# One-hots of the dense preparation in two half buffers, counts turned to keys by tokens once per head

**Profile.** The page is one execution under the profiler, slowest core; times in us unless marked ns, Lnnn a source line. Parts: engine busy times, 40 slices in busy tenths (PEclk is TensorE's granted clock), DMA queues, the critical chain, the costliest instruction groups (busy, mean ns, idle before and its releaser), DMA issues.

```text
span 4581.4 us, 62462 instructions
## 1 busy us (share of the span) xinstructions
PE 3830.0 (84%) x17165; PEld 2227.4 (49%) x17165; DVE 3047.5 (67%) x10688; ACT 2533.1 (55%) x6593; POOL 2873.1 (63%) x2774
## 2 busy tenths in 40 slices
PE   4698898998879987998789887988799869997656
PEld 3344445455455545554456445554555445545523
DVE  5476565248876887678757886688768872184265
ACT  1354444566646764676557664676467637775421
POOL 1177666566766676776667775767577766677600
PEclk9898898999979997998889897999799979997766
DMA  1011111122212221222112221222122212221100
GB/s 26 13 51 48 46 47 42 45 68 62 59 43 72 65 57 40 73 69 55 50 53 74 59 56 48 72 62 59 41 72 69 60 41 73 65 60 50 52 0 2
DMA packets 286870, 240.45 MB, mean 52 GB/s; under 512 B 237281, under 2 KB 237953, under 8 KB 286530
## 3 DMA queue, kind: packets, MB, share of 16 engines
q0 software_dynamic: 88064, 180.53, 14.2%
q1 hardware_dynamic: 190018, 46.55, 4.5%
q10 hardware_dynamic: 8448, 9.44, 0.7%
HBM read 235.25 MB, written 1.05 MB: 52 GB/s over the span
## 4 chain that ended last, share of the span: by engine, by line
PE 56%; DVE 26%; ACT 8%; DVEq 4%; issue 4%; POOL 1%; ACTq 0%; DMA 0%; POOLq 0%
PE bank L879 8%; PE bank L785 7%; PE bank L869 7%; DVE mwork L1840 4%; PE bank L747 4%; PE bank L735 4%; ACT rows L1165 3%; PE bank L848 3%; DVE mwork L1846 2%; PE bank L922 2%; PE bank L935 2%; PE bank L871 2%; PE bank L861 2%; DVE weight L1723 2%; PE bank L1073 2%
## 5 line engine op out<-in xcount | busy, mean ns | idle before, releaser
L675 POOL DMA_INDIRECT rows<-in_kv_table,ids_now x2752 | 2852.8, 1037 | 1391.7 <-issue 952.1
L1165 ACT ACTIVATE rows<-rows,w_ring 128x128 f32<-128x128 f32 x2752 | 870.5, 398 | 39.4 <-DMA rows<-in_kv_table,ids_now 36.9
L879 PE MATMUL bank<-weight,tab 128*128 128x512 f32 x1344 | 713.2, 614 | 0.0
L869 PE MATMUL bank<-part,pick 128*128 128x512 bf16 x2016 | 575.2, 396 | 74.3 <-ACT weight L1223 72.6
L1223 ACT ACTIVATE weight<-bank 128x512 f32<-128x512 f32 x672 | 399.6, 595 | 318.8 <-PE bank L871 316.3
L785 PEld LDWEIGHTS bank<-rows,idf 128*128 128x128 f32 x3264 | 430.6, 210 | 87.2 <-issue 52.0
L1217 ACT ACTIVATE away<-bank,away_from 128x512 bf16<-128x512 f32 x672 | 460.9, 686 | 5.1 <-PE bank L861 5.1
L785 PE MATMUL bank<-rows,idf 128*128 128x128 f32 x3264 | 440.5, 295 | 23.8 <-DVE rows L1546 21.7
L869 PEld LDWEIGHTS bank<-part,pick 128*128 128x128 bf16 x2016 | 193.2, 106 | 368.7 <-ACT weight L1223 155.8
L1840 DVE TENSOR_TENSOR_SCAN mwork<-mwork 128x512 f32<-128x512 f32 x256 | 313.6, 1225 | 23.7 <-ACT mwork L1318 0.4
L1318 ACT ACTIVATE mwork<-dt,negA 128x512 f32<-128x512 f32 x256 | 183.9, 719 | 246.3 <-DVE mwork L1840 218.4
(11 more groups left out here) (307 smaller groups left out, 6306.7 us busy)
## 6 DMA issues: line engine op xcount, KB each, us to landing
rows<-in_kv_table,ids_now POOLq DMA_INDIRECT x2752
tab<-in_kv_table SPq DMA_DIRECT2D x672, 64.0 KB
mwork<-in_W_gT ACTq DMA_DIRECT2D x8, 1024.0 KB
out<-h ACTq DMA_DIRECT2D x8, 128.0 KB, 2.0
xzg<-in_ids_by_feature SPq DMA_DIRECT2D x1, 512.0 KB, 3.6
eW<-in_L_ffn_W SPq DMA_DIRECT2D x2, 256.0 KB
wqpk<-in_L_ffn_Wq_pk SPq DMA_DIRECT2D x2, 128.0 KB
wq<-in_L_ffn_Wq SPq DMA_DIRECT2D x2, 128.0 KB
```

The costliest lines, as they stand in the source:

```text
L675: pool.indirect_dma_start(rows[:, slot, k, :], None, A["kv_table"], bass.IndirectOffsetOnAxis(ap=ids_now[:, parity, c:c + 1], axis=0),).th ...
L869: mm(bank[2][:, :], pick[:, CHUNK * c:CHUNK * c + CHUNK], part[:, h, i, :], start=(i == 0), stop=False)
L879: mm(bank[3][:, :], tab[:, g % TABS, c % PER_TAB, :], weight[:, c % 2, :], start=(c == 0), stop=(c == CHUNKS - 1)).then_inc(acc_ps, 1)
L1165: last = ac(rows[:, slot, k, :], rows[:, slot, k, :], ACT.Copy, scale=w_ring[:, t % RING, c:c + 1])
```

**Timings so far.**

| | before |
|---|---|
| time, median of 3 (lowest to highest) | 4585.34 us (4584.51 to 4585.91) |
| profiled execution, its time / its span | 4583.17 us / 4581.4 us |
| busy PE / PEld | 3830.0 us (84%) / 2227.4 us (49%) |
| busy DVE / ACT / POOL | 3047.5 us (67%) / 2533.1 us (55%) / 2873.1 us (63%) |
| share of the chain that ended last: PE / DVE / ACT | 56% / 26% / 8% |
| in that chain, the one-hots' matmuls (L848) / the `mult` of the one-hots (L1723) | 3% / 2% |
| granted TensorE clock, mean over the span | 0.894 |

**Reference program.**

```python
def _pk(x, Wq_pk, pk_keys):          # HEADS 8, NUM_KEYS 64, PK_TOPK 16, FINAL_TOPK 16
    q = (x @ Wq_pk).reshape(b, n, P, HEADS, DIM_KEY).transpose(2, 0, 1, 3, 4)
    sim = jnp.einsum('pbnhd,pkhd->pbnhk', q, pk_keys)
    scores, idx = jax.lax.top_k(sim, PK_TOPK)
    index = (idx[0][..., :, None] + (idx[1] * NUM_KEYS)[..., None, :]).reshape(b, n, HEADS, 256)
    score = (scores[0][..., :, None] + scores[1][..., None, :]).reshape(b, n, HEADS, 256)
    final_scores, pk_idx = jax.lax.top_k(score, FINAL_TOPK)
    final_indices = jnp.take_along_axis(index, pk_idx, axis=-1)
    return jax.nn.softmax(final_scores, axis=-1), final_indices
kv_scores, indices = _pk(x, Wq_pk, pk_keys)
ind = indices + offsets[None, None, :, None]
k = jnp.einsum('bnhk,bnhkd->bnhd', kv_scores, keys_table[ind])
v = jnp.einsum('bnhk,bnhkd->bnhd', kv_scores, values_table[ind])
```

**Modification.** The one-hots of a tile are made in two halves of 8 places each, in two halves of the same buffer; DVE writes one half while PE reads the other (`hot_read` says that PE is done with a half). PE has the identity as its weights now, and the one-hots move, so that a tile's counts come out as tokens x keys. When a head's four tiles are done, ACT copies the counts to `away` as bf16, four matmuls turn them to keys x tokens in `bank[1]`, and ACT copies these to `rank`. The preparation has 30 steps in place of 16, over the same units.

```diff
--- before.py
+++ after.py
@@ -58,7 +58,8 @@
 AWAY = 256.0
 UNITS0 = TPB * HEADS
 UNITS = TPB * GATHER
-DENSE_PREP = DENSE + TPB * DENSE + 1
+HALVES = 2 * TPB
+DENSE_PREP = DENSE + HALVES * DENSE + 3
 HEAD_STEPS = CHUNKS + 4
 DENSE_STEPS = DENSE_PREP + DENSE * HEAD_STEPS
 PREP_FIRST, PREP_UNITS = 4, 2
@@ -114,7 +115,7 @@
         cand_no = sb("cand_no", [P, NCAND])
         head_base = sb("head_base", [P, HEADS])
         exp_no = sb("exp_no", [P, EXP])
-        key_no = sb("key_no", [P, NKEY, TOPK], BF16)
+        key_no = sb("key_no", [P, NKEY, TOPK // 2], BF16)
         near_no = sb("near_no", [P, NNEAR])
         spread3 = sb("spread3", [P, 2 * NST], BF16)
 
@@ -172,7 +173,7 @@
         pick = sb("pick", [P, NKEY * NKEY], BF16)
         tab = sb("tab", [P, TABS, PER_TAB, 2 * D])
         weight = sb("weight", [P, 2, S])
-        one_hot = weight[:, :, :].rearrange("p a s -> p (a s)").bitcast(BF16).rearrange("p (k r) -> p k r", r=TOPK)
+        one_hot = weight[:, :, :].rearrange("p a s -> p (a s)").bitcast(BF16).rearrange("p (x k r) -> p x k r", x=2, r=TOPK // 2)
         vT, part_rest = weight[:, 0, :], weight[:, 0, :]
         part = sb("part", [P, DENSE, 3, S], BF16)
         rank = sb("rank", [P, DENSE, S], BF16)
@@ -278,7 +279,8 @@
         q_ps, q_sb, sim_ps, sim_half, sim_sb = sem("q_ps"), sem("q_sb"), sem("sim_ps"), sem("sim_half"), sem("sim_sb")
         fsum_in, lnz_in, dense_ready = sem("fsum_in"), sem("lnz_in"), sem("dense_ready")
         sT_ps, sT_top, sT_sb = sem("sT_ps"), sem("sT_top"), sem("sT_sb")
-        hot_in, rank_ps, rank_sb = sem("hot_in"), sem("rank_ps"), sem("rank_sb")
+        hot_in, hot_read, rank_ps, rank_sb = sem("hot_in"), sem("hot_read"), sem("rank_ps"), sem("rank_sb")
+        count_sb = sem("count_sb")
         X_ps, away_in, L_ps, W_in = sem("X_ps"), sem("away_in"), sem("L_ps"), sem("W_in")
         acc_ps, acc_sb, v_ps, v_sb = sem("acc_ps"), sem("acc_sb"), sem("v_ps"), sem("v_sb")
         tab_in = [sem(f"tab_in{i}") for i in range(TABS)]
@@ -654,7 +656,7 @@
             pool.drain()
             pool.affine_select(out=by_key, in_=by_key, compare_op=ALU.not_equal, fill=1.0, base=-NKEY,
                                pattern=[[-1, NKEY], [0, NKEY]], channel_multiplier=1)
-            pool.iota(key_no[:], pattern=[[1, NKEY], [0, TOPK]], base=0, channel_multiplier=0,
+            pool.iota(key_no[:], pattern=[[1, NKEY], [0, TOPK // 2]], base=0, channel_multiplier=0,
                       allow_small_or_imprecise_dtypes=True)
             pool.iota(falling, pattern=[[-1, TOPK]], base=TOPK, channel_multiplier=0,
                       allow_small_or_imprecise_dtypes=True)
@@ -839,14 +841,23 @@
                                             dsim[:, j, h, :, :].rearrange("p s k -> p (s k)"), idf[:])
                     last.then_inc(sT_ps, 1)
 
-                def spread_ranks(h, j):
-                    pe.wait_ge(hot_in, passes(b, h) * TPB + j + 1)
-                    if j == 0:
+                def count_hots(h, j, x):
+
+                    n = passes(b, h) * HALVES + 2 * j + x
+                    pe.wait_ge(hot_in, n + 1)
+                    if j == 0 and x == 0:
                         pe.wait_ge(sT_sb, passes(b, DENSE))
-                        pe.wait_ge(rank_sb, passes(b, h))
-                    for r in range(TOPK):
-                        last = mm(bank[3][:, P * j:P * j + P], one_hot[:, :, r], idb[:],
-                                  start=(r == 0), stop=(r == TOPK - 1))
+                        pe.wait_ge(count_sb, passes(b, h))
+                    for r in range(TOPK // 2):
+                        last = mm(bank[3][:, P * j:P * j + P], idb[:], one_hot[:, x, :, r],
+                                  start=(x == 0 and r == 0), stop=(x == 1 and r == TOPK // 2 - 1))
+                    last.then_inc(hot_read, 1)
+
+                def turn_counts(h):
+                    pe.wait_ge(count_sb, passes(b, h) + 1)
+                    pe.wait_ge(rank_sb, passes(b, h))
+                    for j in range(TPB):
+                        last = mm(bank[1][:, P * j:P * j + P], away[:, P * j:P * j + P], idb[:], start=True, stop=True)
                     last.then_inc(rank_ps, 1)
 
                 def sum_ranks(h, c):
@@ -891,8 +902,11 @@
                     if s < DENSE_PREP:
                         if s < DENSE:
                             turn_sims(s)
-                        if s > DENSE:
-                            spread_ranks(*divmod(s - DENSE - 1, TPB))
+                        half, turn = s - DENSE - 1, s - DENSE - 2
+                        if turn > 0 and turn % HALVES == 0:
+                            turn_counts(turn // HALVES - 1)
+                        if 0 <= half < DENSE * HALVES:
+                            count_hots(half // HALVES, half % HALVES // 2, half % 2)
                     else:
                         h, c = divmod(s - DENSE_PREP, HEAD_STEPS)
                         if 1 <= c <= CHUNKS:
@@ -1227,10 +1241,13 @@
                         if s < DENSE:
                             act.wait_ge(sT_ps, passes(b, s) + 1)
                             ac(part[:, s, 0, :], bank[1 + s][:, :], ACT.Copy).then_inc(sT_top, 1)
-                        elif s > DENSE and (s - DENSE) % TPB == 0:
-                            h = (s - DENSE) // TPB - 1
-                            act.wait_ge(rank_ps, passes(b, h + 1) * TPB)
-                            ac(rank[:, h, :], bank[3][:, :], ACT.Copy).then_inc(rank_sb, 1)
+                        elif s > DENSE and (s - DENSE) % HALVES == 0:
+                            act.wait_ge(hot_read, passes(b, (s - DENSE) // HALVES) * HALVES)
+                            ac(away[:], bank[3][:, :], ACT.Copy).then_inc(count_sb, 1)
+                        elif s > DENSE + 2 and (s - DENSE - 2) % HALVES == 0:
+                            h = (s - DENSE - 2) // HALVES - 1
+                            act.wait_ge(rank_ps, passes(b, h) + 1)
+                            ac(rank[:, h, :], bank[1][:, :], ACT.Copy).then_inc(rank_sb, 1)
                     else:
                         h, c = divmod(s - DENSE_PREP, HEAD_STEPS)
                         odd = (GATHER + h) % 2
@@ -1597,7 +1614,7 @@
                 ts(bestf[:, HEADS:ROWS, :], besti[:, HEADS:ROWS, :], float(NKEY), None, ALU.mult)
                 if not opening(b):
                     if b > 1:
-                        dve.wait_ge(rank_ps, passes(b - 1, DENSE) * TPB)
+                        dve.wait_ge(hot_in, passes(b - 1, DENSE) * HALVES)
                     dve.tensor_copy(didx[:, j, :, :, :], by_side[2])
                 dve.drain()
 
@@ -1711,24 +1728,28 @@
                     tt(part[:, h, 2, :], part_rest, part[:, h, 1, :], ALU.subtract).then_inc(sT_sb, 1)
                     dve.drain()
 
-                def rank_hots(h, j):
-                    if h > 0 or j > 0:
-                        dve.wait_ge(rank_ps, passes(b, h) * TPB + j)
+                def rank_hots(h, j, x):
+
+                    n = passes(b, h) * HALVES + 2 * j + x
+                    if n >= 2:
+                        dve.wait_ge(hot_read, n - 1)
+                    picks = slice(TOPK // 2 * x, TOPK // 2 * (x + 1))
+                    full = [P, NKEY, TOPK // 2]
+                    hot = [one_hot[:, x, NKEY * side:NKEY * side + NKEY, :] for side in range(2)]
                     for side in range(2):
-                        hot = one_hot[:, NKEY * side:NKEY * side + NKEY, :]
-                        tt(hot, key_no[:], bc(didx[:, j, h, side, :], [P, NKEY, TOPK], 1), ALU.is_equal)
+                        tt(hot[side], key_no[:], bc(didx[:, j, h, side, picks], full, 1), ALU.is_equal)
                     dve.drain()
                     for side in range(2):
-                        hot = one_hot[:, NKEY * side:NKEY * side + NKEY, :]
-                        last = tt(hot, hot, bc(dcnt[:, j, h, side, :], [P, NKEY, TOPK], 1), ALU.mult)
+                        last = tt(hot[side], hot[side], bc(dcnt[:, j, h, side, picks], full, 1), ALU.mult)
                     last.then_inc(hot_in, 1)
 
                 for s in range(lo, hi):
                     if s < DENSE_PREP:
                         if s < DENSE:
                             split_sims(s)
-                        elif s < DENSE + DENSE * TPB:
-                            rank_hots(*divmod(s - DENSE, TPB))
+                        elif s < DENSE + DENSE * HALVES:
+                            half = s - DENSE
+                            rank_hots(half // HALVES, half % HALVES // 2, half % 2)
                     yield
 
             def attend(b, i, free):
```

**Outcome.** Run time went up by 1.8%.

The changed kernel takes 4666.73 us (median of 4 runs, 4664.5 to 4669.23) against 4585.06 us before (median of 4, 4584.51 to 4585.91): a ratio of 1.0179, with a 95% interval of 1.0166 to 1.0192. It is slower by 82 us.

A forecast was written before the change was run, and what follows sets the result against it. It took strict DVE-PE alternation, 4.7 us a round, as the bound in the preparation. Removing 106 us of waiting, less 59 us of DVE work and 8 us of turning, plus 5 us from the clock, gave 44 us: 4541 us, range 4508 to 4569.

The forecast's parts named there:

- PE, at 0.12 us a matmul or less, needs at most 2 us per round: One-hots' matmuls in the preparation: PE needs at most 2 us per round and is no longer the bound; DVE is.
- the half buffers: Preparation: PE's eight matmuls of one half run beside DVE's work on the other, taking away 106 us of DVE's waiting.
- DVE's added work: Eight DVE operations per round instead of four, 0.427 us each: a round costs about 3.4 us, 59 us over 84 rounds.
- The turning of the counts: An ACT copy and four matmuls behind each head: hidden for two heads, about 1.2 us exposed after the third, 8 us in all.
- The way to lose that was named: Half-size operations and drains cost 0.6 us each, attention's row maxima queue behind them on DVE; round about 5 us, 4610 us.
- a better clock: PE pauses less and should more often have its full clock: a small gain, perhaps 5 us.

**Why the prediction was wrong.**

The prediction said 4541 us, faster by 44 us; the kernel took 4666.73 us, slower by 82 us.

**The main cause.** The one-hots lie with their 8 places innermost, so the moving operand of each matmul takes one bf16 value every 16 bytes. Read like that, a matmul of 128 columns comes every 0.226 us at a granted clock of 1.00 and of 0.50 alike, against 0.06 us (clock 1.00) or 0.10 us (0.50) when the values are neighbours. With nothing changed in the new kernel but that the matmuls move neighbouring values (which leaves the right counts out), it took 4540.4 us: the distance alone costs 126 us, more than the whole loss of 82 us.

**The step that failed: "PE, at 0.12 us a matmul or less, needs at most 2 us per round", and is therefore no longer the bound.** A round is one tile of one head: DVE writes its one-hots and 16 matmuls add them up. The price was taken from the kernel before, where the same buffer was read at a distance of 32 bytes too, but as weights, and the contiguous identity moved. The prediction carried the price of one operand over to the other. Measured, PE needs 3.79 us a round, more than DVE's 3.04 us. The prediction also looked at the one-hots alone and left out PE's other work in the same stretch, which at 2 us a round would have fitted. In the last preparation the one-hots' matmuls keep PE busy for 46.4 us (20.4 before) and other matmuls for about 16 us more, 62 of 67 us together; before, the stretch took 57 us and PE was idle for 21 of them. So PE, not DVE, became the bound, and DVE's wait for PE grew from 106.4 to 124.8 us over the kernel instead of going away. With the operands swapped and the counts turned, but one full buffer as before, the kernel took 4774.58 us, 188 us more than before. PE was as slow there (16 matmuls in 3.88 us) while DVE stood still, so DVE's writing into the same buffer is not what slows it.

The Trainium skill has a rule that bears on this, in "SBUF — State Buffer", under "Door 1: The DMA port swizzle": memory lines of 16 bytes, where "consecutive accesses to the same 16-byte line hit full bandwidth (need ≥2 hits per line to absorb SRAM access latency)". The runs agree in so far as 16 and 32 bytes, both one value per line, cost the same 0.23 us. They differ on the threshold for this operand at a granted clock of 1.00: two values per line (8 bytes) still took 0.11 us, and with four (4 bytes) it was 0.06 us. At a clock of 0.50 two values per line were nearly as fast as four (0.11 against 0.10 us). The page goes on to say that a stride of 8 bf16 values is free; for a moving operand this was the slow case, and for weights it cost little (eight were loaded in 0.57 us).

**What held: the half buffers.** That they remove most of DVE's wait was right. With the half buffers alone (one-hots as weights, no turning) the kernel took 4537.26 us, 49 us faster than before, and the wait fell from 106.4 to 25.8 us. The forecast of 4541 us is near the time of this part, and near the 4540.4 us of the whole change with neighbouring moving values, but partly by luck, as the next paragraph shows. The range of 4508 to 4569 us would have held the change without its second part.

**DVE's added work was over-estimated.** The sum had 59 us over the 84 rounds for eight half-size operations a round in place of four whole ones, at 0.427 us each. Each took 0.42 us, but two back to back took 0.76 us, and a round took DVE 3.04 us rather than 3.4. DVE's busy time in the changed kernel grew by 35 us. Against that, the sum let the whole wait go, where 25.8 us stay in the kernel with the half buffers alone; 80.6 us of wait less 27.4 us of added busy time there is 53 us, near the 49 us measured. The two errors, 32 us too much work and 26 us too much wait, nearly cancel, and neither made the forecast miss.

**The turning of the counts** was put at 8 us. The kernel that moves neighbouring values and turns took 4540.4 us, the one that neither moves one-hots nor turns 4537.26 us; their runs overlap, so the cost is small and its size stays open.

**The way to lose that was named** (half-size operations at 0.6 us each, a round at about 5 us, 4610 us) was not the one that came: they took 0.42 us.

**What to carry to other kernels.**

When an operand changes its role on PE, from weights to moving, its access pattern has to be priced anew: a price from the trace holds for the role it was measured in. Add PE's whole list up over the stretch, not only the matmuls of the change: 3.79 us a round looked shorter than the 4.7 us of before, but with about 16 us of other matmuls it filled 62 of 67 us. Lay the moving operand out so that 16 bytes give at least four bf16 values, as in the runs here at 0.06 us, or make sure that the slower matmul still fits under the engine that it runs beside (here 1.09 us under 1.5 us at a distance of 8 bytes). And when a change has two parts that do not need each other, cost them apart: here the half buffers brought 49 us and the swapped operands cost 129 us on top of that.

**What the runs showed of the hardware.**

- The interval of matmuls with 128 moving bf16 columns, by the distance of the values, at a granted clock of 1.00: 0.06 us at 2 and 4 bytes, 0.11 us at 8, 0.23 us at 16 and at 32. At a granted clock of 0.50 the first two are 0.10 us and the others are the same. The lower clock thus costs nothing where the distance already sets the pace: 16 such matmuls of the changed kernel took 3.79 us at both.
- Weights are far less touched. In the kernel with the half buffers alone, weights 16 bytes apart were loaded at 140 to 181 ns each against 95 to 153 ns for the contiguous identity in the kernel with neighbouring moving values. Still, eight loads took 0.57 us and their matmuls 0.70 us at a granted clock of 1.00, and the matmuls 1.07 us at 0.50.
- With the values far apart PE shows as busy in the profile though its matmuls come more slowly, and the busier PE had the lower granted clock; why it had is open. In the kernel that swept the distance, the third preparation (4 bytes) and the fifth (16 bytes) have these rows in the table of windows:

```profile
1785.00:1831.00 46.00, 31.26 (x269) 25.50 (x268) 41.45 (x136) 13.50 (x49) 23.41 (x23) 0.76 0.12 32
...
2757.00:2821.00 64.00, 60.66 (x276) 39.00 (x274) 43.16 (x137) 14.43 (x50) 24.88 (x25) 0.55 0.10 27
```

At 4 bytes PE is busy for 31 of 46 us at a granted clock of 0.76, at 16 bytes for 61 of 64 us at 0.55.

The forecast counted about 5 us for a better clock. In the changed kernel the mean granted clock was lower, 0.887 over its profiled execution against 0.894 before. It was higher where the one-hots are read fast: 0.905 with the half buffers alone and 0.908 with neighbouring moving values. What that brought in time was not measured apart.
